# Block 0 of the first attention prepared inside the first mixture's part of the program

## The chip, the cores and the metric

The kernel runs on one core of a Trainium2 chip. The metric is the device time of one execution in microseconds (us), the median of three runs for the kernel before.

## The reference

The input x is 4096 rows of 256 numbers (64 sequences of 64). Four stages follow each other.

1. A mixture of 8 experts with 2 shared ones: each row goes to the 2 experts with the highest scores, and each expert is `down(leaky(x gate) * (x up))`. The shared experts see every row.
2. Self attention over each sequence, 16 heads of 16, with a relative position bias, and x added to the result.
3. A second attention with layer norms, 16 heads of 64, one shared key and value head and a bias.
4. A mixture of 64 experts, 8 for each row, and the residual.

What the change touches is the beginning of stage 2:

```python
q = jnp.einsum('bsd,ed->bse', hidden_states, Wq)   # hidden_states: the result of stage 1
k = jnp.einsum('bsd,ed->bse', hidden_states, Wk)
v = jnp.einsum('bsd,ed->bse', hidden_states, Wv)
scores = q k^T / sqrt(16) + bias;  out = softmax(scores) v;  x = x + out Wo
```

## The kernel before

The program has three parts, each a block with one instruction stream for each engine, and all engines meet at the end of a part: `first_experts` (stage 1), `attentions` (stages 2 and 3) and `slot_experts` (stage 4). The rows are 32 tiles of 128, in 8 blocks (NB) of 4 tiles (TPB). `acc` in the on-chip memory holds all rows. `wide` is one large buffer in which the parts put their own tiles over each other.

The first mixture works on sorted rows: each expert's rows lie in slots, and 20 groups (NG1) of four 128-row blocks are loaded, multiplied and scattered. Its loop runs over n up to NG1 + 3, as a pipeline: at step n PE transposes the rows of group n, multiplies group n - 1 with gate and up, transposes the hidden values of n - 2 (line 582) and multiplies those of n - 3 with down (lines 441 to 443). ACT (line 672) and DVE (line 858) each scale two of the four results into `ys`, and GpSimd (POOL) scatters the four blocks of a group to `y1_rows` in the device memory by indirect DMA (line 431). SP loads the scattered rows of the first half back, and DVE adds them to `acc` (`add_rows`, lines 765 and 766, which count `added1`). The rows of the second half are added later, in first attention.

First attention (`attention1`) takes 35 slots, one for each tile and three to finish. A block of 4 tiles needs eight preparations, which the kernel calls items: 0 and 1 transpose the block's rows into hT (line 1021), 2 and 3 make the keys kT, 4 and 5 the queries qT (line 1026), 6 and 7 the values (line 1032). ACT copies out the results of items 0 and 2 to 6 (lines 1127, 1130, 1133 and 1140), DVE those of 1 and 7 (lines 1188 and 1196). Items 6 and 7 are spread by four copies each into `vbd`, a buffer of zeros with the values of two heads side by side. POOL clears vbd (line 992). For the keys, POOL's `keys_apart` (line 974) multiplies kT with `own2`, a mask of two columns, into `kpd`, where each head has its own lines; own2 comes from six small instructions (lines 955 to 967). The items of block b + 1 are done in the slots of block b, by the list SLOT_ITEMS. Those of block 0 are done ahead of the slots, at the start of the part, all eight in a row.

In slot n, PE makes the scores of tile n (line 1046), DVE adds the bias (line 1202) and takes the maxima, POOL subtracts them, ACT takes the exponential, DVE sums, POOL normalizes, PE transposes (line 1056) and multiplies with the values (line 1072) and with wo (line 1080), and DVE adds x. PE's scores wait for `kpd_ready` and for `item_out` of the queries. All orders are written out by hand, engine by engine, and the loops are unrolled.

`item_out` counts the items that were copied out, in order, and `item_ps` those that PE finished. `item_bank` gives the bank of the accumulator memory (PSUM) that an item writes: banks 1 to 7 and then 0 for the eight items of block 0, and bank 1 for all later ones.

The start of first attention on PE and the order of POOL's start:

```python
pe.wait_ge(a1_in, 64)
for k in range(ITEMS):
    item(k)
...
for w in range(YR):
    pool.wait_ge(y1_out[w], returned(w, NG1))
pool.memset(wide[:, 4096:8192], 0.0).then_inc(v_zero, 1)
keys_apart(0, 0)
keys_apart(0, 1)
```

## Time and profile before

| | us |
|---|---|
| median of 3 runs | 1688.45 |
| lowest and highest run | 1686.02, 1695.77 |
| the profiled execution | 1695.35 |
| its span in the profile | 1693.6 |
| first mixture, until the last matmul | 249 |
| from there to the start of first attention | 19 |
| first attention | from 268 to about 550 |
| second attention | to about 1195 |
| last mixture | from 1204.5 to the end |

The profile was taken of one execution, and its rows are in microseconds from the start of the span. A row of the view in order of time has the start, the duration, the engine, the line of the kernel, the operation, what is written and read, the number of instructions merged into the row, and in brackets how long the engine stood idle before it and what released it. PE is the matrix engine and PEld its weight loads; matmuls overlap, so a row of many matmuls ends later than the next may start. "issue" is idle time for which the profile shows nothing that was waited for.

### The profile page before, as it was taken

To read this page: it belongs to the slowest core of one execution; us is meant where nothing else is said; L and a number is where in the kernel's file an instruction comes from. 1 tells how busy PE (TensorE), PEld (TensorE's weight loads), DVE (VectorE), ACT (ScalarE), POOL (GpSimd) and SP (SyncE) were. 2 spreads that over 40 slices of the span, in tenths; PEclk is the share of its full clock that TensorE was granted. 3 is DMA by queue.
4 is the path that set the end of the run, shared out by engine and by line. 5 is a ranking of instruction groups with operands and counts; after the bars stand their busy time and mean duration, and the time that the engine had idled before them with its cause. 6 is when DMAs were issued, how large, how long until landed. Compare 5 with 4: busy or idle time off the path is not lost. (4 is left out here: it accounts for less than half of the span.)

```text
span 1693.6 us, 34678 instructions
## 1 busy us (share of the span) xinstructions
PE 1378.7 (81%) x11604; PEld 1100.1 (65%) x11605; DVE 1130.8 (67%) x2697; ACT 815.9 (48%) x1587; POOL 977.3 (58%) x922
## 2 busy tenths in 40 slices
PE   5979985778887799999999999870398888888781
PEld 3768972555554577777777777650387778778771
DVE  6665772898775546879788797882144456666666
ACT  3334541444452355656657566441266654555551
POOL 4577674655653111365474654777277776666674
PEclk9989996999999899999999999985699998999996
DMA  9987562599871000011121211287666688888875
GB/s 288 311 239 221 169 210 59 160 270 269 246 221 52 27 1 2 33 70 55 48 83 42 80 53 49 78 293 203 192 193 188 201 277 264 272 274 275 265 218 194
DMA packets 193524, 281.23 MB, mean 166 GB/s; under 512 B 28515, under 2 KB 160240, under 8 KB 190582
## 3 DMA queue, kind: packets, MB, share of 16 engines
q1 hardware_dynamic: 145446, 155.12, 32.2%
q0 software_dynamic: 34560, 84.30, 13.9%
q10 hardware_dynamic: 13392, 40.11, 7.3%
q8 instruction: 81, 1.33, 0.3%
q14 instruction: 45, 0.37, 0.1%
HBM read 137.66 MB, written 152.25 MB: 171 GB/s over the span
## 5 line engine op out<-in xcount | busy, mean ns | idle before, releaser
L2364 POOL DMA_INDIRECT y_rows<-se_ys,se_yidx x320 | 318.3, 995 | 160.1 <-issue 123.5
L1524 POOL DMA_INDIRECT x_slots<-wide,a_sidx x256 | 258.0, 1008 | 76.3 <-issue 70.7
L1511 POOL TENSOR_TENSOR flat<-flat,a_rs 128x512 f32<-128x512 f32 x64 | 69.9, 1093 | 239.9 <-DVE a_rs L2006 239.5
L2405 PE MATMUL ps<-ident,se_xs 128*128 128x128 f32 x640 | 91.9, 291 | 127.4 <-DMA se_xs<-x_slots 112.2
L2416 PE MATMUL ps<-se_xsT,se_up 128*128 128x128 f32 x1280 | 172.9, 293 | 0.0
L2405 PEld LDWEIGHTS ps<-ident,se_xs 128*128 128x128 f32 x640 | 77.0, 149 | 147.3 <-issue 140.3
L2416 PEld LDWEIGHTS ps<-se_xsT,se_up 128*128 128x128 f32 x1280 | 167.2, 211 | 0.1
L2512 DVE TENSOR_SCALAR se_ys<-ps,se_tail 128x256 f32<-128x256 f32 x160 | 70.1, 480 | 131.7 <-DMA y_rows<-se_ys,se_yidx 103.9
L2438 ACT COPY se_up<-w_up 128x256 f32 x320 | 106.0, 402 | 102.1 <-issue 100.6
L2390 PE MATMUL ps<-wide,se_hT 128*128 x640 | 152.3, 381 | 3.1 <-DVE se_hT L2503 3.0
L2390 PEld LDWEIGHTS ps<-wide,se_hT 128*128 128x128 f32 x640 | 116.3, 192 | 16.4 <-issue 3.9
L1594 PE MATMUL ps<-w_up,flat 128*128 128x256 f32 x512 | 117.3, 382 | 4.5 <-ACT flat L1773 4.4
L981 POOL TENSOR_TENSOR flat<-flat,a_mx 128x1024 f32<-128x1024 f32 x32 | 60.8, 1901 | 100.8 <-DVE a_mx L1209 100.8
L1594 PEld LDWEIGHTS ps<-w_up,flat 128*128 128x128 f32 x512 | 96.8, 191 | 25.0 <-issue 6.4
L1634 PE MATMUL ps<-w_up 128*128 128x256 f32 x448 | 107.9, 389 | 3.7 <-ACT flat L1837 3.7
L431 POOL DMA_INDIRECT y_rows<-wide,e_tail_i x80 | 79.6, 995 | 31.2 <-issue 23.1
L2452 ACT ACTIVATE se_ys<-ps,se_tail 128x256 f32<-128x256 f32 x160 | 67.0, 470 | 58.7 <-DMA y_rows<-se_ys,se_yidx 47.5
L1634 PEld LDWEIGHTS ps<-w_up 128*128 128x128 f32 x448 | 82.6, 191 | 19.2 <-ACT flat L1837 5.1
L2503 DVE SCALAR_TENSOR_TENSOR se_hT<-ps,se_hT 128x512 f32<-128x512 f32 x80 | 54.9, 687 | 39.4 <-ACT se_hT L2446 38.4
L2005 DVE TENSOR_REDUCE a_rs<-flat 128x8 f32<-128x520 f32 x64 | 44.4, 694 | 54.9 <-ACT flat L1762 51.3
L1026 PE MATMUL ps<-wide 128*128 128x512 f32 x128 | 67.9, 660 | 11.0 <-DVE wide L1188 10.3
L2446 ACT ACTIVATE se_hT<-ps 128x512 f32<-128x512 f32 x80 | 47.7, 597 | 57.4 <-PE ps L2416 56.2
(363 smaller groups left out, 3463.1 us busy)
## 6 DMA issues: line engine op xcount, KB each, us to landing
x_slots<-wide SPq DMA_DIRECT2D x50, 1032.0 KB, 13.6
se_xs<-x_slots SPq DMA_DIRECT2D x80, 516.0 KB, 4.8
se_got<-y_rows ACTq DMA_DIRECT2D x56, 512.0 KB
wide<-x_slots SPq DMA_DIRECT2D x20, 516.0 KB, 5.0
e_xr<-in_x SPq DMA_DIRECT2D x16, 512.0 KB, 8.0
w_up<-in_up SPq DMA_DIRECT2D x8, 1024.0 KB, 18.2
wide<-in_down SPq DMA_DIRECT2D x5, 1024.0 KB, 10.2
y_rows<-se_ys,se_yidx POOLq DMA_INDIRECT x320
```

The source lines that it names most:

```text
L431: pool.indirect_dma_start(out=y1_rows[g // GPB], out_offset=bass.IndirectOffsetOnAxis(ap=tail_i[:, g % TR1, b:b + 1], axis=0), in_=ys[g % ...
L1026: last = pe.matmul(bank, w[:, c, m * P:(m + 1) * P], hT[:, c, :], start=(c == 0), stop=(c == C - 1))
L1511: pool.tensor_tensor(pn[:, m % 2].rearrange("p j h k -> p h j k"), sc[:, m % 2, :, :, 0:S], rs[:, m % 2].rearrange("p (h j) -> p h j", h=2 ...
L1524: pool.indirect_dma_start(out=x_slots, out_offset=bass.IndirectOffsetOnAxis(ap=sidx[:, r % 2, t, k_:k_ + 1], axis=0), in_=stage[:, t, k_, ...
L1594: last = pe.matmul(ps[:, 7, 0:D], oT[:, j, :], wo[:, j, :], start=(j == 0), stop=(j == J2 - 1))
L1634: last = pe.matmul(bank[:, a * 2 * P:(a + 1) * 2 * P], wq[:, c, (2 * jj + a) * P:(2 * jj + a + 1) * P], xT_[:, c, u * 2 * P:(u + 1) * 2 * ...
L2364: pool.indirect_dma_start(out=y_rows, out_offset=bass.IndirectOffsetOnAxis(ap=yidx[:, (w - 2) % TR, b:b + 1], axis=0), in_=ys[:, w % 2, b, ...
L2390: last = pe.matmul(y_bank(w, side)[:, (b % 2) * D:(b % 2 + 1) * D], hT[:, w % 2, b, :], w_dn[:, bass.ds(e[b], 1), :].rearrange("p o n -> p ...
L2405: last = pe.transpose(ps[:, b // 2, (b % 2 * C + c) * P:(b % 2 * C + c + 1) * P], xs[:, w % XR, b, c * P:(c + 1) * P], ident[:])
L2416: last = pe.matmul(z_bank(w - 1)[:, b * P:(b + 1) * P], up[:, (w - 1) % 2, b, c, :], xsT[:, (w - 1) % 2, b, c, :], start=(c == 0), stop=(c ...
L2438: last = act.copy(up[:, w % 2, b], w_up[:, bass.ds(e[b], 1)].rearrange("p o c m -> p (o c) m"))
L2512: last = dve.tensor_scalar(ys[:, w % 2, b, :], y_bank(w, 1)[:, (b - 2) * D:(b - 1) * D], tail[:, (w - 2) % TR, b, 1:2], None, ALU.mult)
```

## The change

The items of block 0 move from the start of first attention into the last step of the first mixture's loop and behind it. To make that possible, the definitions of kpd, qT, kT, hT, own, own2 and the four semaphores, and the functions that issue an item on PE, move ahead of `first_experts`.

- POOL: the six instructions that make own2 (`own_heads`) go to the start of the program. keys_apart(0, 0) and keys_apart(0, 1) go behind the last scatter, at the end of the mixture's part. Clearing vbd stays at the start of first attention.
- PE: items 0 and 1 are issued in the last step of the loop, ahead of the down matmuls of the last group, with a wait for `added1` to be 1. Items 2 to 7 follow the loop, with waits for the row copies and for ACT and DVE to have read banks 4 and 5. All of the eight items' PE work is in the mixture's part.
- ACT: the copy-outs of items 0 and 2 to 5 follow its loop; those of the queries wait for `y1_out[2]`, since qT takes the place of a `ys` buffer.
- DVE: the copy-out of item 1 goes behind the last `ys` and ahead of the last `add_rows`.
- In first attention there remain, for block 0, item 6 on ACT and item 7 on DVE, the spreading of the values, both behind the clearing of vbd.

Its core:

```diff
@@ POOL, first_experts
                     pool.iota(pad_i[:], pattern=[[0, 1]], base=0, channel_multiplier=-1).then_inc(made, 1)
+                    own_heads(pool)
...
+                    pool.wait_ge(own_step, 6)
+                    keys_apart(pool, 0, 0)
+                    keys_apart(pool, 0, 1)
@@ PE, first_experts
                         g = n - 3
+                        if g == NG1 - 1:
+                            pe.wait_ge(added1, 1)
+                            rows_item(pe, 0, 0, item_bank(0))
+                            rows_item(pe, 0, 1, item_bank(1))
...
+                    pe.wait_ge(a1_in, 64)
+                    pe.wait_ge(item_out, 2)
+                    keys_queries_item(pe, 2, item_bank(2))
+                    pe.wait_ge(ya_done, NB + NG1)
+                    keys_queries_item(pe, 3, item_bank(3))
+                    pe.wait_ge(yb_done, NG1)
+                    keys_queries_item(pe, 4, item_bank(4))
+                    keys_queries_item(pe, 5, item_bank(5))
+                    values_item(pe, 0, item_bank(6))
+                    values_item(pe, 1, item_bank(7))
@@ ACT, first_experts
+                    act.wait_ge(item_ps, 1)
+                    act.copy(hT[:, 0, :], item_bank(0)).then_inc(item_out, 1)
+                    for c in range(C):
+                        act.wait_ge(item_ps, 3 + c)
+                        act.copy(kT[:, c, :], item_bank(2 + c)).then_inc(item_out, 1)
+                    act.wait_ge(y1_out[2], returned(2, NG1))
+                    for c in range(C):
+                        act.wait_ge(item_ps, 5 + c)
+                        act.activation(qT[:, 0, c, :], item_bank(4 + c), ACT.Copy, scale=DK1 ** -0.5).then_inc(item_out, 1)
@@ DVE, first_experts
+                        if g == NG1 - 1:
+                            dve.wait_ge(item_ps, 2)
+                            dve.tensor_copy(hT[:, 1, :], item_bank(1)).then_inc(item_out, 1)
                         if NG1 - 1 <= n:
                             add_rows(n - (NG1 - 1))
@@ POOL, attention1
                 pool.memset(wide[:, 4096:8192], 0.0).then_inc(v_zero, 1)
-                keys_apart(0, 0)
-                keys_apart(0, 1)
                 later.pool_constants(pool)
@@ PE, attention1
-                pe.wait_ge(a1_in, 64)
-                for k in range(ITEMS):
-                    item(k)
@@ ACT, attention1
-                for k in range(ITEMS):
-                    item(k)
+                item(6)
@@ DVE, attention1
-                for k in range(ITEMS):
-                    item(k)
+                item(7)
                 later.dve_constants(dve)
```

## Rows read from the trace of the kernel before

**Rows 1.** The page, busy time of each engine with its share of the span

```profile
PE 1378.7 (81%) x11604; PEld 1100.1 (65%) x11605; DVE 1130.8 (67%) x2697; ACT 815.9 (48%) x1587; POOL 977.3 (58%) x922
```

**Rows 2.** Busy time by stretch; columns: stretch, length, five engines, granted clock, DMA share, GB/s

```profile
249.00:268.00 19.00, 0.00 (x0) 0.00 (x0) 4.40 (x5) 0.76 (x2) 9.19 (x9) 0.60 0.25 88
...
287.00:550.00 263.00, 211.57 (x2690) 141.88 (x2690) 207.12 (x304) 111.70 (x170) 148.48 (x80) 0.94 0.68 197
```

**Rows 3.** In order of time, the end of the first mixture

```profile
239.60 1.22 DVE L766 TENSOR_TENSOR acc<-acc,e_xr 128x1024 f32<-128x1024 f32 x1
...
247.13 0.38 PE L441 MATMUL ps<-e_wh,e_hh 128*128 x1 [1.72 <-DVE e_hl L851]
...
248.92 0.84 ACT L672 ACTIVATE wide<-ps,e_tail_w 128x256 f32<-128x256 f32 x2 [2.62 <-PE ps L443]
...
250.08 0.87 DVE L858 TENSOR_SCALAR wide<-ps,e_tail_w 128x256 f32<-128x256 f32 x2
...
253.36 1.23 DVE L766 TENSOR_TENSOR acc<-acc,e_xr 128x1024 f32<-128x1024 f32 x1
...
258.36 0.98 POOL L431 DMA_INDIRECT y_rows<-wide,e_tail_i  x1 [0.30 <-issue]
259.64 0.98 POOL L431 DMA_INDIRECT y_rows<-wide,e_tail_i  x1 [0.30 <-issue]
```

**Rows 4.** In order of time, the start of first attention

```profile
268.14 0.10 POOL L955 MEMSET a_own<- 128x8 f32 x1 [7.52 <-POOLq L192]
...
269.66 3.51 POOL L992 MEMSET wide<- 128x4096 f32 x1
270.16 0.69 DVE L1188 COPY wide<-ps 128x512 f32<-128x512 f32 x1 [15.58 <-PE ps L1021]
...
275.39 1.90 POOL L974 TENSOR_TENSOR wide<-wide,a_own 128x1024 f32<-128x1024 f32 x1 [2.22 <-ACT wide L1130]
...
282.75 1.50 ACT L1140 COPY wide<-ps 64x256 f32<-64x256 f32 x4 [1.13 <-PE ps L1032]
...
284.48 1.73 DVE L1196 COPY wide<-ps 64x256 f32<-64x256 f32 x4 [13.62 <-PE ps L1032]
...
286.81 1.23 DVE L1202 TENSOR_TENSOR flat<-ps,wide 128x1024 f32<-128x1024 f32 x1
```

**Rows 5.** PE in order of time, block 0's keys, queries and values, and a later item

```profile
270.91 10.08 PE L1026 MATMUL ps<-wide 128*128 128x512 f32 x16 [0.79 <-DVE wide L1188]
280.82 3.62 PE L1032 MATMUL ps<-wide 128*128 128x256 f32 x16
...
326.27 1.99 PE L1026 MATMUL ps<-wide 128*128 128x512 f32 x4
328.10 1.03 PE L1056 MATMUL ps<-ident,flat 128*128 128x128 f32 x8
```

**Rows 6.** In order of time, the meeting behind second attention

```profile
1194.07 0.96 POOL L1524 DMA_INDIRECT x_slots<-wide,a_sidx  x1 [0.30 <-issue]
1204.55 0.25 SPq L2343 DMA_DIRECT2D se_be_row<-block_expert  x1
```

**Rows 7.** POOL in order of time, its first weights in the first mixture

```profile
14.18 4.56 POOL L395 TENSOR_TENSOR e_wl<-wide,e_wh 128x768 fp32r<-128x768 f32 x2 [11.12 <-ACT e_wh L602]
```

**Rows 8.** Busy time by stretch, where the granted clock (third column from the end) changes

```profile
248.00:250.00 2.00, 0.88 (x7) 0.67 (x6) 1.97 (x2) 0.84 (x2) 1.55 (x2) 1.00 0.93 305
...
252.00:253.00 1.00, 0.00 (x0) 0.00 (x0) 0.90 (x1) 0.00 (x0) 0.69 (x2) 0.98 0.26 98
...
276.00:277.00 1.00, 1.00 (x3) 0.38 (x2) 0.00 (x0) 0.00 (x0) 1.00 (x1) 0.57 0.17 9
...
290.00:291.00 1.00, 1.00 (x2) 0.53 (x3) 0.00 (x0) 0.00 (x0) 1.00 (x1) 0.76 0.03 0
```

**Rows 9.** The long idle stretch of PE: in order of time, and DMA queues from 306 to 311

```profile
310.04 1.12 PE L1046 MATMUL ps<-wide 32*64 32x128 f32 x20 [4.96 <-issue]
...
311.20 1.22 DVE L1202 TENSOR_TENSOR flat<-ps,wide 128x1024 f32<-128x1024 f32 x1 [3.43 <-PE ps L1046]
...
q8 instruction: 1, 0.02, 1.3%
```

More of the change, by code:

```diff
@@ new lines, in build, with item_bank, rows_item @@
+        own, own2 = sb("own", [P, 8]), sb("own2", [P, 2])
+        own_step = sem("own_step")
+        item_ps, item_out, kpd_ready, s_ps = sem("item_ps"), sem("item_out"), sem("kpd_ready"), sem("a1_s_ps")
+        def item_bank(k):
+            return ps[:, (1, 2, 3, 4, 5, 6, 7, 0)[k] if k < ITEMS else 1, :]
+        def rows_item(pe, b, c, bank):
+            for t in range(TPB):
+                last = pe.transpose(bank[:, t * P:(t + 1) * P], acc[:, b * TPB + t, c * P:(c + 1) * P], ident[:])
+            last.then_inc(item_ps, 1)
@@ new lines, in keys_queries_item, with values_item @@
+        def keys_queries_item(pe, i, bank):
+            w, m = (wk, wk, wq, wq)[i - 2], i % 2
+            for c in range(C):
+                last = pe.matmul(bank, w[:, c, m * P:(m + 1) * P], hT[:, c, :], start=(c == 0), stop=(c == C - 1))
+            last.then_inc(item_ps, 1)
+        def values_item(pe, pair, bank):
+            for a in range(2):
+                t = 2 * pair + a
+                for c in range(C):
+                    last = pe.matmul(bank[:, a * D:(a + 1) * D], hT[:, c, t * P:(t + 1) * P], wv[:, c, :],
+                                     start=(c == 0), stop=(c == C - 1))
+            last.then_inc(item_ps, 1)
@@ new lines, in own_heads @@
+        def own_heads(pool):
+            pool.memset(own[:], 1.0).then_inc(own_step, 1)
+            pool.wait_ge(own_step, 1)
+            pool.affine_select(out=own[:], in_=own[:], compare_op=ALU.is_ge, fill=0.0, base=0,
+                               pattern=[[-DK1, 8]], channel_multiplier=1).then_inc(own_step, 1)
+            pool.wait_ge(own_step, 2)
+            pool.affine_select(out=own[:], in_=own[:], compare_op=ALU.is_ge, fill=0.0, base=DK1 - 1,
+                               pattern=[[DK1, 8]], channel_multiplier=-1).then_inc(own_step, 1)
+            pool.wait_ge(own_step, 3)
+            pool.tensor_tensor(own2[:], own[:, 0:2], own[:, 2:4], ALU.add).then_inc(own_step, 1)
+            pool.wait_ge(own_step, 4)
+            pool.tensor_tensor(own2[:], own2[:], own[:, 4:6], ALU.add).then_inc(own_step, 1)
+            pool.wait_ge(own_step, 5)
+            pool.tensor_tensor(own2[:], own2[:], own[:, 6:8], ALU.add).then_inc(own_step, 1)
@@ L188, in first_experts, with keys_apart @@
+        def keys_apart(pool, b, c):
+            pool.wait_ge(item_out, b * ITEMS + 3 + c)
+            wait(pool, s_ps, (b - 1) * TPB)
+            kk = kT[:, c, :].rearrange("p (s k) -> p s k", s=SPB)
+            pool.tensor_tensor(kpd[:, b % 2, c], kk.unsqueeze(2).to_broadcast([P, SPB, 2, S]),
+                               own2[:].unsqueeze(1).unsqueeze(3).to_broadcast([P, SPB, 2, S]),
+                               ALU.mult).then_inc(kpd_ready, 1)
         def first_experts():
@@ L875, in attention1 @@
             PAIRS, RG = H1 // 2, 4
-            kpd = wide[:, 0:4096].rearrange("p (b c s h k) -> p b c s h k", b=2, c=C, s=SPB, h=2)
             vbd = wide[:, 4096:8192].rearrange("p (b t j s h d) -> p b t j s h d", b=2, t=TPB, j=PAIRS, s=2, h=2)
-            at = A1_FREE
-            def part(n):
-                nonlocal at
-                at += n
-                assert at <= E2 * D
-                return wide[:, at - n:at]
-            qT = part(2 * C * BT).rearrange("p (b c n) -> p b c n", b=2, c=C)
-            kT = part(C * BT).rearrange("p (c n) -> p c n", c=C)
-            hT = part(C * BT).rearrange("p (c n) -> p c n", c=C)
-            own = sb("own", [P, 8])
-            own2 = sb("own2", [P, 2])
             sc = flat[:, 0:4096].rearrange("p (w h k) -> p w h k", w=TPB, h=H1)
@@ L921, in live @@
                 return 0 <= n < NT
-            def item_bank(k):
-                return ps[:, (1, 2, 3, 4, 5, 6, 7, 0)[k] if k < ITEMS else 1, :]
             RETURNED_FROM = 2
@@ L999, in slot @@
                     if t in (1, 2) and b + 1 < NB:
-                        keys_apart(b + 1, t - 1)
+                        keys_apart(pool, b + 1, t - 1)
                     if live(n):
@@ L1012, in item @@
                     b, i = k // ITEMS, k % ITEMS
-                    wait(pe, item_out, k if k >= ITEMS else 2 if k >= 2 else 0)
+                    pe.wait_ge(item_out, k)
                     bank = item_bank(k)
                     if k >= LATER:
-                        last = later.item_pe(pe, k - LATER, ps[:, 1, :])
+                        later.item_pe(pe, k - LATER, ps[:, 1, :]).then_inc(item_ps, 1)
                     elif i < 2:
@@ L1019, in item @@
                             pe.wait_ge(added1, b + 1 if b < 4 else 4 + 2 * (b - 3) * TPB)
-                        for t in range(TPB):
-                            last = pe.transpose(bank[:, t * P:(t + 1) * P],
-                                                acc[:, b * TPB + t, i * P:(i + 1) * P], ident[:])
+                        rows_item(pe, b, i, bank)
                     elif i < 6:
-                        w, m = (wk, wk, wq, wq)[i - 2], i % 2
-                        for c in range(C):
-                            last = pe.matmul(bank, w[:, c, m * P:(m + 1) * P], hT[:, c, :],
-                                             start=(c == 0), stop=(c == C - 1))
-                    else:
-                        for a in range(2):
-                            t = 2 * (i - 6) + a
-                            for c in range(C):
-                                last = pe.matmul(bank[:, a * D:(a + 1) * D], hT[:, c, t * P:(t + 1) * P],
-                                                 wv[:, c, :], start=(c == 0), stop=(c == C - 1))
-                    last.then_inc(item_ps, 1)
+                        keys_queries_item(pe, i, bank)
+                    else:
+                        values_item(pe, i - 6, bank)
                 def scores(n):
```

43 lines of the change are left out of this document (16 added, 27 removed).

## The prediction

> **What bounds the kernel now.** I read the page first. TensorE (PE) is busy for 81% of the span, an average over stages with different limits [rows 1]. So I asked for the busy time by stage. The 263 us of first attention keep PE at 212 us, which is near its limit. The 19 us just ahead of it, from 249 to 268, hold no PE instruction at all [rows 2]. Then I read both ends of that hole in order of time.
>
> The first mixture ends like this. PE's last matmuls (block group 19) start at 247.13, after 1.72 us in which PE waited for VectorE (DVE) to write the low halves of the hidden values. ScalarE (ACT) and DVE scale the results until 249.76 and 250.95. DVE then waits for a transfer and adds the last returned rows until 254.59. GpSimd (POOL) is behind all of them: it issues the scatters of y one after another, about 1.29 us apart, and the last one ends at 260.62 [rows 3]. Each part of the program ends in a meeting of all engines, and the next part begins 7.52 us after POOL's last instruction, at 268.14 on every engine [rows 4]. The meeting is therefore set by POOL.
>
> First attention then starts cold. PE prepares block 0: the rows, the second half of them copied out by DVE at 270.16, keys and queries from 270.91 (16 records), values from 280.82 (16 records) [rows 5]. ACT spreads the first half of the values at 282.75 and DVE the second half at 284.48, until 286.21. Only then does DVE add the bias to the first scores, at 286.81 [rows 4]. From there on each tile waits for the one before, so whatever is saved ahead of 286.81 should move everything behind it. I take 286.81 as the landmark: it stands 18.67 us after the start of the part.
>
> **What the change removes behind the meeting.** Rows, keys, queries and the two keys_apart leave this stretch, as do the six small POOL instructions that make own2 (269.66 minus 268.14 is 1.52 us; the two keys_apart take 1.90 us each, the first at 275.39). What must still happen there is the clearing of vbd on POOL (3.51 us), because that memory holds buffers of the mixture, then ACT's four copies (1.50), then DVE's four (1.73), then DVE's constants. With the hand-over times between engines as they are (0.07 to 0.23 us each), and the clearing starting about 0.05 us after the start, this is 0.05 + 3.51 + 0.07 + 1.50 + 0.23 + 1.73 = 7.1 us, and 0.6 us more (286.81 minus 286.21) to the first bias addition: 7.7 us after the start instead of 18.67. That is a gain of 11.0 us. Scores of tile 0 run on PE during the clearing and are hidden by it [rows 4].
>
> **What it adds ahead of the meeting.** (a) POOL: two keys_apart of 1.90 us after the last scatter. Their keys are there: PE starts them when the rows are copied, about 251.7, and needs 1.83 us an item at the full clock [rows 5], so the second is copied by about 256, ahead of 260.62. POOL then ends at about 260.62 + 3.9 = 264.5. Nothing in this trace shows a POOL computation between the last scatter and the meeting. The two ends are: the 7.52 us count from POOL's last instruction, whatever it is (+3.9 us), or they are a settling of the scatters, which runs on beneath the spreading (+0). At the other meeting of the trace the last scatter ends at 1195.03 and SP issues at 1204.55, a gap of 9.52 us [rows 6]. There, real data had to land; here, the last blocks are mostly padding. So about 2 us may belong to landing and 7.5 us look like a fixed price that begins when the last engine arrives. I take +3.9 us and keep 0 for the range.
>
> (b) PE: eight transposes fit into the 1.72 us ahead of 247.13 in which PE stands still; the rows they need are added by 240.82. They cost nothing; were they late, the y of group 19 would be late by under 1 us, and POOL has a queue of scatters ahead of it. The copies of the rows go to ACT after 249.76 and to DVE after 250.95; DVE's takes 0.69 us, so it is the last and ends at 251.65, and ACT's, of the same size, is done well before [rows 3, 4]. DVE's copy fits ahead of its last row addition, which waits for a transfer anyway. Then four items of 1.83 us and 3.55 us of values: PE ends at 251.7 + 7.3 + 3.55 = 262.6 at the full clock, ahead of POOL's 264.5. ACT's extra copies follow PE's items and end before 260; its wait for y1_out[2] is for group 17, whose last scatter is the ninth from the end and so ends about 250 (259.64 less 8 times 1.29 is 249.3), with nothing else queued behind it than the query copies. (c) own_heads at the start of the program: 1.5 us at most, in a stretch where POOL waits 11.12 us for its first input [rows 7]. Nothing. (d) SP has no new transfer; its start moves with the meeting, 3.9 us later, while DVE reaches its first use of the loaded rows two slots on. Nothing.
>
> **The clock.** At the end of the mixture the granted clock is 1.00. It falls to 0.50 at about 253, PE having stood still since 249, and in first attention it stays there from 268.1 until about 276.8, 8.7 us of work; it falls again near 290.5, after the sparse stretch around DVE's copies [rows 8]. After the change, PE is dense from 251.7 to 262.6, then idle to the start and nearly idle for 7 us more, so the level at the landmark will be 0.50 (1.2 GHz) where it was 1.00 (2.4 GHz). What runs there until it rises is one to two slots of preparations and scores. In the trace those ran partly at 0.50 already (from 290.5). I price the difference at +1.0 us, bounds 0 and +2.5: at half clock an item takes 1.83 us more, and one item or less lies on the way of the next scores.
>
> **Sum.** -11.0 + 3.9 + 1.0 = -6.1 us. The profiled execution took 1695.35 us around its span of 1693.6; it would become 1689.2. It stands 6.9 us above the median of the three runs, 1688.45. The hole is in every run, so I apply the sum to the median: 1682.3 us.
>
> **A stall that may or may not stay.** In slot 4, PE stands still for 4.96 us in the middle of the score matmuls, with "issue" as the cause, and one 16 KB packet of the instruction queue moves in that stretch [rows 9]. DVE waited 3.43 us for these scores. PE would now be some 11 us earlier against SP's transfers at that place and 80 recorded instructions (8, 16 and 16 matmuls with their weight loads) fewer lie between the start of the part and it. A stall of this kind could be missed, met, or moved. I leave it in.
> The Trainium skill, page "Runtime: NRT & Kernel Launch", section "Instruction fetch mechanics", says that instructions are fetched in 16 KiB blocks ahead of time, that crossing a block is mostly hidden, and that a taken branch out of the window must wait for a fetch. By the second half the fixed part of the meeting is paid after the last arrival, which would give the sum above; by the first half the 4.96 us should not have been there, and would not be there after the change, for a sum near -9.5 us. The packet size agrees with the row; the stall speaks against "hidden".
>
> **Rivals.**
> 1. The stall goes (17%). For: less DMA traffic at that moment, another distance from the start. Against: nothing in the change touches fetching. -6.1 - 3.4 = -9.5 us, 1679.
> 2. The meeting hides the spreading (13%). For: only scatters were last at both meetings. Against: the even 7.5 us. T0 stays 268.14: -11.0 + 1.0 = -10.0 us, 1678.5. Together with rival 1, 1675.
> 3. PE arrives last (12%), the case that ends slower. If the clock falls at 253 and does not return, four items and the values take twice 10.85 us: PE ends at 251.7 + 21.7 = 273.4 instead of 262.6, the part starts at 280.9, the bias addition at 288.6 instead of 286.81, and with the clock term the kernel is 2.8 us slower: 1691.2. It decides against the change from the point where PE ends after about 270.6. If it comes back after 8.7 us of work, as in first attention, PE ends near 266.3 (1.26 us at the full clock, 7.4 at half, 5.9 at the full one) and 1.8 us of the gain go. Against: from 248 to 250 PE was busy for 0.88 of 2 us and kept 1.00 [rows 8], and now its pause is 2.7 us where it was 19.
> 4. The gain is absorbed later (5%): 1688. For: SP's transfers fill much of first attention's time. Against: no engine there waits for a transfer that starts at a fixed time.
> 5. A new fetch stall or another lasting loss of over 8.4 us (3%).
> The change can't fail to do what it says: the moved instructions are unrolled in a fixed order.
>
> **How the numbers follow.** The forecast (50%) has its own range of 1680 to 1685. The full range takes in rivals 1 and 2 together and rival 3: 1675 to 1691.5; what is left out is most of rival 5 and scatter of the median. A measurement of this kernel can tell about 0.5%, which is 8.4 us: 1680.0 and 1696.9. Faster by more: rivals 1 and 2 and the quick edge of the forecast, 0.35. Slower by more: rival 5 and a worse form of 3, 0.05. Within: 0.60.
>
> **What would show it.** L974 twice between the last scatter and the meeting, on POOL; start of the part 7.5 us behind them, near 272; bias addition (L1202's successor) 7.7 us after the start, near 279.8. PE's last matmul of values near 262.6 with a granted clock of 1.00. Wrong if the start stays at 268 (rival 2), if PE's values end after 265 (rival 3), or if the landmark moves by 7 us and the end does not (rival 4).

## The result and the profile after

| | before | after |
|---|---|---|
| median, us | 1687.18 (20 runs) | 1683.34 (20 runs) |
| lowest and highest run, us | 1678.76, 1699.61 | 1674.26, 1691.45 |
| span of the profiled execution, us | 1693.6 | 1682.6 |

The ratio of after to before is 0.9959 with a 95% interval of 0.9939 to 0.9979, some 7 us less; the medians differ by 3.8 us. The forecast was -6.1 us, or 1682.3 us. The kernel is faster by 0.4%: the interval stays below 1, though the size is under the 0.5% that the prediction took a measurement to be able to tell. The forecast was taken off the median of three runs, 1688.45, and the median of 20 is 1.3 us lower; so the 1683.3 owes its closeness to 1682.3 in part to chance, and the places in the trace say more than the medians.

The page of after, busy time of each engine, answers to [rows 1]. The counts of instructions are the same, and PE is busy for 10 us less:

```profile
PE 1368.7 (81%) x11604; PEld 1090.4 (65%) x11605; DVE 1127.8 (67%) x2697; ACT 815.6 (48%) x1587; POOL 979.7 (58%) x922
```

Busy time by stretch, the two stretches that answer to [rows 2] (columns: stretch, length, PE, PEld, DVE, ACT, POOL, granted clock, DMA share, GB/s). The hole now holds 11.00 us of PE, and first attention is what it was: 212.53 us of PE in 263.

```profile
250.00:266.00 16.00, 11.00 (x31) 5.84 (x29) 1.84 (x2) 2.37 (x4) 10.18 (x8) 0.93 0.07 24
277.00:540.00 263.00, 212.53 (x2694) 142.50 (x2692) 206.69 (x304) 112.15 (x171) 149.47 (x80) 0.94 0.71 197
```

In order of time, the end of the mixture and the start of first attention (columns as in [rows 3]). In this kernel L491 is the scatter, L243 keys_apart, L207, L213 and L220 the items on PE, L1040 the clearing, L1172 and L1227 the spreading, L1082 the scores and L1233 the bias addition:

```profile
242.30 1.04 PE L207 MATMUL ps<-ident,acc 128*128 128x128 f32 x8
...
244.18 0.38 PE L504 MATMUL ps<-e_wh,e_hh 128*128 x1 [0.84 <-DVE e_hl L939]
...
248.74 8.81 PE L213 MATMUL ps<-wide 128*128 128x512 f32 x16 [2.81 <-DVE wide L951]
...
256.94 0.98 POOL L491 DMA_INDIRECT y_rows<-wide,e_tail_i  x1 [0.30 <-issue]
257.39 3.62 PE L220 MATMUL ps<-wide 128*128 128x256 f32 x16
257.93 3.78 POOL L243 TENSOR_TENSOR wide<-wide,own 128x1024 f32<-128x1024 f32 x2
...
269.34 3.51 POOL L1040 MEMSET wide<- 128x4096 f32 x1 [7.62 <-POOLq L251]
...
272.94 1.50 ACT L1172 COPY wide<-ps 64x256 f32<-64x256 f32 x4 [14.75 <-POOL wide L1040]
...
274.57 1.73 DVE L1227 COPY wide<-ps 64x256 f32<-64x256 f32 x4 [22.70 <-ACT wide L1172]
...
276.90 1.23 DVE L1233 TENSOR_TENSOR flat<-ps,wide 128x1024 f32<-128x1024 f32 x1
```

Everything that was to move has moved. SP's first transfer of the part starts at 269.24, and the other engines with it. The last scatter ends at 257.92, the part starts 11.32 us later (before: 7.52), and the bias addition stands 7.66 us behind the start (before: 18.67). From last scatter to bias addition it is 18.98 us where it was 26.19.

Of the 11.0 us between the two profiled spans, 2.7 us are the mixture, whose last scatter fell earlier in this execution though none of its work was taken away; 7.2 us are the change; and some 1.2 us lie in first attention. The seventh bias addition comes 46.7 us after the first, where it was 48.2, and the last one 247.0 us, where it was 248.2. That last part is chance: in two more traces of the same kernel (after_again and pad128, below) the seventh comes at 50.7 and 51.3 and the last at 251.7 and 251.9. Up to the end of second attention the gain is carried: its last scatter, at 1194.07 before [rows 6], comes 11.03 us earlier. At the meeting behind it 1.4 us are lost (10.91 us from the end of the last scatter to SP's first transfer, 9.52 before), and the last mixture is as much shorter. The two rows in this kernel:

```profile
1183.04 0.96 POOL L1554 DMA_INDIRECT x_slots<-wide,a_sidx  x1 [0.30 <-issue]
1194.91 0.25 SPq L2373 DMA_DIRECT2D se_be_row<-block_expert  x1
```

### The profile page after: what moved, and what is told of

Same layout as the page of the kernel before. It is cut to its first block and busy times, and to the rows that moved or that the text cites. A ratio compares the mean times of both kernels' runs of the same rounds, so it can differ in the third digit from the quotient of the medians.

```text
span 1682.6 us, 34680 instructions
## 1 busy us (share of the span) xinstructions
PE 1368.7 (81%) x11604; PEld 1090.4 (65%) x11605; DVE 1127.8 (67%) x2697; ACT 815.6 (48%) x1587; POOL 979.7 (58%) x922
## 5 line engine op out<-in xcount | busy, mean ns | idle before, releaser
L2446 PE MATMUL ps<-se_xsT,se_up 128*128 128x128 f32 x1280 | 167.0, 287 | 0.0
L2446 PEld LDWEIGHTS ps<-se_xsT,se_up 128*128 128x128 f32 x1280 | 161.0, 204 | 0.1
L491 POOL DMA_INDIRECT y_rows<-wide,e_tail_i x80 | 79.9, 999 | 26.7 <-issue 22.4
L213 PE MATMUL ps<-wide 128*128 128x512 f32 x128 | 66.6, 649 | 12.1 <-DVE wide L1219 8.5
```

The source lines that it names most:

```text
L491: pool.indirect_dma_start(out=y1_rows[g // GPB], out_offset=bass.IndirectOffsetOnAxis(ap=tail_i[:, g % TR1, b:b + 1], axis=0), in_=ys[g % ...
L2446: last = pe.matmul(z_bank(w - 1)[:, b * P:(b + 1) * P], up[:, (w - 1) % 2, b, c, :], xsT[:, (w - 1) % 2, b, c, :], start=(c == 0), stop=(c ...
```

## Experiments

In all of them "last scatter" is the end of the mixture's last scatter on POOL, "start" is SP's first transfer of first attention, and "landmark" is the first bias addition. The last scatter ended between 254.9 and 263.8 in these traces, whatever the kernel, so places are told from these and not from the start of the span. keys_behind, pe_last, half_clear, warm and pad128 were run once each; of them only places in the trace are read, and no time.

### keys_behind: is the price ahead of the meeting POOL's last instruction?

The two keys_apart go back behind the meeting, behind the clearing; the rest of the change stays.

```diff
-                    pool.wait_ge(own_step, 6)
-                    keys_apart(pool, 0, 0)
-                    keys_apart(pool, 0, 1)
...
                 pool.memset(wide[:, 4096:8192], 0.0).then_inc(v_zero, 1)
+                pool.wait_ge(own_step, 6)
+                keys_apart(pool, 0, 0)
+                keys_apart(pool, 0, 1)
```

> The two keys_apart of block 0 go back behind the meeting, after the clearing of vbd; everything else stays as in the changed kernel. If the meeting is a fixed 7.5 us after the last engine's last instruction, the next part starts 7.5 us after the last scatter (11.3 in the changed kernel), the scores can only start 3.5 + 3.8 us later, and the first bias addition stands about 16.3 us after the last scatter instead of 19.0. If the spreading ahead of the meeting was hidden in part by a settling of the scatters, the first bias addition comes less than 2 us earlier, or later than 19.0.

In order of time; the last scatter ends at 261.15:

```profile
268.66 0.37 SPq L1005 DMA_DIRECT2D flat<-in_x  x1
...
272.23 3.76 POOL L243 TENSOR_TENSOR wide<-wide,own 128x1024 f32<-128x1024 f32 x2
...
277.24 0.11 DVE L1944 MEMSET a_free<- 128x64 f32 x1 [1.52 <-POOL a_blk_i L1521]
...
277.87 1.22 DVE L1233 TENSOR_TENSOR flat<-ps,wide 128x1024 f32<-128x1024 f32 x1
```

The start is back at 7.51 us after the last scatter, and 3.81 us were the two keys_apart. The meeting doesn't hide POOL's work: rival 2 is out. The landmark is 9.21 us after the start instead of 7.66, because the constant of second attention that POOL makes behind the clearing now comes behind the two keys_apart as well, and DVE waits 1.52 us for it; but it is 16.72 after the last scatter instead of 18.98. POOL's work cost 3.8 us ahead of the meeting and only 1.55 behind it, where the clearing and the spreading cover the rest.

### pe_last: what does an engine cost that arrives last?

PE computes the values three more times, so that it arrives after POOL. The repeats change nothing in the result.

```diff
+                    for again in range(3):
+                        for t in range(TPB):
+                            for c in range(C):
+                                pe.matmul(item_bank(6 + t // 2)[:, t % 2 * D:(t % 2 + 1) * D], hT[:, c, t * P:(t + 1) * P],
+                                          wv[:, c, :], start=(c == 0), stop=(c == C - 1))
                     values_item(pe, 0, item_bank(6))
```

> TensorE computes block 0's values three more times ahead of the meeting (the repeats are overwritten with the same numbers), so that it ends about 10.6 us later, near 13.7 us after the last scatter, well behind GpSimd (3.8 us after it). If the meeting costs 7.5 us after whoever comes last, the next part starts near 21.2 us after the last scatter. If the 7.5 us are mostly GpSimd's own (its queue of scatters settling), it starts 2 to 4 us after TensorE's end, near 16 to 18. The kernel is slower than the changed one by 10 or by 5 to 6 us.

In order of time:

```profile
260.04 3.80 POOL L243 TENSOR_TENSOR wide<-wide,own 128x1024 f32<-128x1024 f32 x2
268.87 3.62 PE L220 MATMUL ps<-wide 128*128 128x256 f32 x16
272.77 0.37 SPq L1013 DMA_DIRECT2D flat<-in_x  x1
```

PE ends at 272.49 and the part starts 0.28 us later, while POOL had ended at 263.84, 8.93 us ahead. That is less than either of the two prices that were expected. The 7.5 us therefore belong to POOL and run beside PE's work; PE's own late arrival costs 0.3 us and not 7.5. This is what rival 3 had wrong: PE would have had to end after about 269 in the changed kernel to cost anything at all.

### half_clear: what follows the clearing

The clearing goes in two halves, block 0's half first. ACT and DVE both wait for that half alone and no longer for each other, so they spread the values of block 0 side by side.

```diff
-                pool.memset(wide[:, 4096:8192], 0.0).then_inc(v_zero, 1)
+                pool.memset(wide[:, 4096:6144], 0.0).then_inc(v_zero, 1)
+                pool.memset(wide[:, 6144:8192], 0.0).then_inc(v_zero, 1)
...
-                        if b == 0:
-                            act.wait_ge(v_zero, 1)
+                        if b < 2:
+                            act.wait_ge(v_zero, b + 1)
...
-                        if b == 0:
-                            dve.wait_ge(v_zero, 1)
-                            dve.wait_ge(item_out, k)
+                        if b < 2:
+                            dve.wait_ge(v_zero, b + 1)
```

> The clearing of vbd is split: the half of block 0 first (about 1.8 us instead of 3.5), and ACT and DVE spread their halves of the values at the same time instead of one after the other. If the way from the start of the part to the first bias addition is clearing, ACT's copies, DVE's copies and the constants in a row, it falls from 7.7 to 1.8 + 1.75 + 0.7 = 4.3 us, and the kernel gains 3.4 us. If the scores of tile 0 at half clock or the constants are next, it stays above 5 us.

```profile
277.19 0.11 DVE L1944 MEMSET a_free<- 128x64 f32 x1 [1.17 <-POOL a_blk_i L1521]
...
277.82 1.23 DVE L1233 TENSOR_TENSOR flat<-ps,wide 128x1024 f32<-128x1024 f32 x1
```

With the start at 272.29 the landmark is 5.53 us behind it. That is 2.1 us less than in after and 1.2 more than expected: DVE was done with the spreading at 276.03 and then waited 1.17 us for a constant of second attention that POOL makes behind the clearing. The 0.6 us that the prediction had put down to "DVE's constants" depend on POOL as soon as the spreading gets shorter.

### warm: the price of the clock

28 transposes, whose results nothing reads, keep PE busy behind tile 0's scores.

```diff
                 def slot(n, items):
                     if live(n):
                         scores(n)
+                    if n == 0:
+                        for i in range(28):
+                            pe.transpose(ps[:, 1, i % 4 * P:(i % 4 + 1) * P], acc[:, i % 4, 0:P], ident[:])
```

> 28 transposes into a free bank, of which nothing is used, fill TensorE's idle time between the scores of tile 0 and the first rows of block 1. If the half clock there costs time, as the prediction priced with 1.0 us, the granted clock is 1.00 from about 278 on instead of 284 and the second bias addition comes 6.3 us after the first instead of 7.3. If what bounds these slots is elsewhere, the distance stays within 0.3 us of 7.3.

From the landmark to the next bias addition it took 7.43 us, and 7.31 in after: no gain. The rows on PE tell why. First before, then after, then this kernel: the second transposes of block 1 and its first keys item.

```profile
287.59 0.66 PE L1021 MATMUL ps<-ident,acc 128*128 128x128 f32 x4 [0.68 <-ACT wide L1127]
289.94 3.25 PE L1026 MATMUL ps<-wide 128*128 128x512 f32 x4 [1.69 <-DVE wide L1188]
```

```profile
278.15 1.11 PE L207 MATMUL ps<-ident,acc 128*128 128x128 f32 x4 [0.68 <-ACT wide L1159]
280.05 3.43 PE L213 MATMUL ps<-wide 128*128 128x512 f32 x4 [0.79 <-DVE wide L1219]
```

```profile
275.70 0.66 PE L207 MATMUL ps<-ident,acc 128*128 128x128 f32 x4 [0.68 <-ACT wide L1162]
278.05 3.56 PE L213 MATMUL ps<-wide 128*128 128x512 f32 x4 [1.69 <-DVE wide L1222]
```

The transposes take 0.66 us at 2.4 GHz and 1.11 at 1.2 GHz, but the item behind them waits for a copy by DVE: the wait shrinks from 1.69 to 0.79 us as they grow. And the item itself, 1.99 us at the full clock, ran mostly at the low one in before too, at 3.25 us against 3.43. So the whole difference on the path is about 0.2 us. This run doesn't show the price of an item that is at the full clock before and at the low one after, for in none of the three was it at the full one.

### keys_dve: the keys on another engine

DVE takes the two keys_apart over from POOL, ahead of the meeting.

```diff
-                    pool.wait_ge(own_step, 6)
-                    keys_apart(pool, 0, 0)
-                    keys_apart(pool, 0, 1)
...
+                    dve.wait_ge(own_step, 6)
+                    keys_apart(dve, 0, 0)
+                    keys_apart(dve, 0, 1)
```

> VectorE, which is idle there, spreads the keys of block 0 ahead of the meeting (two instructions of about 1.2 us, done before the last scatter ends), and GpSimd goes from its last scatter straight to the meeting. If GpSimd's last instruction of any kind starts the 7.5 us, the next part starts 7.5 us after the last scatter and the first bias addition stands 15.2 us after it (19.0 in the changed kernel), a gain of 3.8 us over the changed kernel and about 11 us (0.65%) over the one before. If the spreading on GpSimd had been hidden by something else, nothing is gained over the changed kernel.

The start is 7.51 us and the landmark 15.17 us after the last scatter, 3.8 less than in after. The ratio is 0.9956 [0.9925, 0.9987], median 1681.79: in time this is not told apart from after (0.9959, and 0.9964 in its repeat), so the 3.8 us are shown at the landmark only. In the profiled execution 2.4 us are lost again until the seventh bias addition (49.15 us after the landmark, 46.71 in after).

### all_ahead: what can be had at this place

Everything of block 0 goes ahead of the meeting: DVE clears block 0's half of vbd as soon as the mixture's buffers beneath it were scattered and takes the two keys_apart, ACT and DVE spread the values there. POOL clears the other half behind the meeting, and DVE's constants move to slot 1.

```diff
+                    dve.wait_ge(y1_out[0], returned(0, NG1))
+                    dve.memset(wide[:, 4096:6144], 0.0).then_inc(v0_zero, 1)
+                    dve.wait_ge(own_step, 6)
+                    keys_apart(dve, 0, 0)
+                    keys_apart(dve, 0, 1)
+                    dve.wait_ge(v0_zero, 1)
+                    dve.wait_ge(item_ps, 8)
+                    for dst, src in value_parts(0, 1):
+                        last = dve.tensor_copy(dst, src)
+                    last.then_inc(item_out, 1)
...
-                pool.memset(wide[:, 4096:8192], 0.0).then_inc(v_zero, 1)
+                pool.memset(wide[:, 6144:8192], 0.0).then_inc(v_zero, 1)
```

> Everything of block 0 is done ahead of the meeting: VectorE clears block 0's half of vbd once group 18's scatters have landed, spreads the keys and its half of the values, ScalarE spreads its half; GpSimd ends with the last scatter, and VectorE's constants of second attention move one slot on. If the 7.5 us belong to GpSimd alone, all of this (ending about 5 us after the last scatter) is hidden beneath them, the part starts 7.5 us after the last scatter, and only the scores (1.2 us at half clock) stand ahead of the first bias addition, about 9 us after the last scatter: 10 us better than the changed kernel and 17 us (1.0%) better than the one before. If the meeting costs more when VectorE and ScalarE come late, the part starts up to 5 us later.

In order of time; the last scatter ends at 258.62:

```profile
252.35 1.76 DVE L969 MEMSET wide<- 128x2048 f32 x1 [2.80 <-DMA y_rows<-wide,e_tail_i]
...
258.32 1.50 ACT L775 COPY wide<-ps 64x256 f32<-64x256 f32 x4 [1.18 <-PE ps L220]
...
260.06 1.73 DVE L976 COPY wide<-ps 64x256 f32<-64x256 f32 x4 [3.73 <-PE ps L220]
...
266.13 0.37 SPq L1031 DMA_DIRECT2D flat<-in_x  x1
...
267.65 1.23 DVE L1244 TENSOR_TENSOR flat<-ps,wide 128x1024 f32<-128x1024 f32 x1 [5.87 <-PE ps L1105]
...
295.62 0.65 PE L1131 MATMUL ps<-flat,wide 128*32 128x64 f32 x32 [4.24 <-DVE acc L1272]
...
307.78 2.08 PE L213 MATMUL ps<-wide 128*128 128x512 f32 x2 [4.58 <-issue]
```

DVE ends at 261.79, 3.2 us after POOL, and the start isn't later for it: 7.51 us after the last scatter. The landmark is 9.03 us behind the last scatter, 10 us better than in after. The ratio is 0.9914 [0.9886, 0.9942], median 1675.22. A second measurement of the same kernel:

> The same variant again, on the chip of its moved form: 0.991 of the kernel before, the first bias addition 9.0 us after the last scatter, and TensorE's stall ahead of instruction 4044 or 4300.

It gave 0.9913 [0.9883, 0.9943], median 1678.09, and a landmark at 9.03. This version beats both kernels: its median is 10.0 us below that of the changed kernel run beside it (after_again, 1685.19), 8 us by the ratios. In the traces part of the 10 us at the landmark is lost again: the seventh bias addition comes 53.0 and 50.9 us after it in the two traces, and 46.7 to 51.3 in three traces of after. The last two rows show where: a stall without a cause ("issue") in slot 5, and a wait of 4.24 us for DVE in slot 4. What they are is the question of the remaining runs.

### after_again and pad128: how steady is the stall

The changed kernel once more; then the same with 128 idle instructions meant for PE's stream, of which the built program held none, so that it is one more trace of the changed kernel.

> The changed kernel itself on the same chip as its two variants: 0.996 of the kernel before, as in its 20 runs, and the first bias addition 19.0 us after the last scatter. It is there so that the variants are compared on one chip; a distance of more than 0.5 us from 19.0 would say that the landmarks are not repeatable.

> 128 empty instructions on TensorE in its idle time after the scores of tile 0. TensorE's long stall with the cause issue has stood at the same matmul (the 13th of the scores of tile 3) in both kernels, though 80 instructions less lie between the start of the part and it. If the place is a fixed position in the instruction stream (a block of fetched instructions), it moves 128 instructions ahead, into tile 2 or 3's earlier work, or, if that block is passed without a stall, 128 instructions behind it. If it is a matter of time or of the transfers, it stays within a microsecond at the same time after the start of the part (26 us).

The repeat gave 0.9964 [0.9936, 0.9993]. In both the landmark is 18.98 us after the last scatter. PE's stall in the scores of tile 3, in order of time in after, the repeat and the third trace:

```profile
299.09 0.65 PE L1082 MATMUL ps<-wide 32*64 32x128 f32 x20 [3.95 <-issue]
```

```profile
302.03 1.12 PE L1082 MATMUL ps<-wide 32*64 32x128 f32 x20 [6.39 <-issue]
```

```profile
303.66 1.12 PE L1082 MATMUL ps<-wide 32*64 32x128 f32 x20 [7.14 <-issue]
```

In all of after it is the only idle time of PE over 1.5 us that the view in order of time puts down to issue. It is always ahead of the same 20 matmuls, and its length varies from 3.95 to 7.14 us in one and the same kernel. These 3.2 us are most of the 4.6 us by which the seventh bias addition moves, from 46.7 to 51.3 us after the landmark; and 4.6 us are two thirds of the change's gain.

In the program as built, this place is instruction 4044 of PE's stream in after, half_clear, keys_behind and keys_dve and 4043 in before (4.96 us, [rows 9]). In warm, pe_last, all_ahead and its repeat the stall stood at 4299 or 4300. These places are 256 instructions apart, so it sits where one stretch of 256 ends, at one such place or the next.

### ahead_moved: can the place be chosen

44 tiny matmuls of 32 x 32 by one column, whose result nothing reads, are added on PE ahead of the meeting to all_ahead, which shifts the later instructions by 177.

```diff
+                    pe.wait_ge(item_out, 4)
+                    for i in range(44):
+                        pe.matmul(ps[0:32, 3, 0:1], wk[0:32, 0, 0:32], wk[0:32, 0, 0:1], start=True, stop=True)
```

> The variant with everything ahead of the meeting, with 44 tiny matmuls more on TensorE behind the values (their results are not used), so that the rest of its program stands 177 instructions further from the start. In all kernels so far TensorE's long stall stood ahead of an instruction whose number in its program leaves 203 or 204 when divided by 256: number 4044 or 4300. If such a boundary is the cause, the stall now comes ahead of number 4044 again, which is in the scores of tile 2, after 8 of 32 matmuls, or ahead of 4300, just ahead of the output matmuls of tile 2, where TensorE waits 4.2 us for VectorE anyway and the stall costs little (kernel at about 1671). If it is a matter of time, it stays 37 us after the start of the part.

```profile
302.62 0.59 PE L1142 MATMUL ps<-wide 128*128 128x256 f32 x1 [9.85 <-issue]
...
303.81 1.08 PE L1134 MATMUL ps<-flat,wide 128*32 128x64 f32 x32 [0.61 <-DVE acc L1275]
```

The stall went to the boundary where it was wanted, at 4299, one matmul ahead of PE's wait for DVE, and that wait shrank from 4.24 to 0.61 us. But the stall took 9.85 us there, for a ratio of 0.9928 [0.99, 0.9956] and no gain over all_ahead. Its place follows the count of instructions, its length does not.

### after_late and late_singles: what the stall waits for

In the stretch ahead of it, nothing moves in the profile's DMA view but very small packets. The DMA queues of after from 280 to 290, and SP in order of time (in before and all_ahead the stall comes 5 to 12 us behind the dense stretch of small packets, with other loads under way as well: in all_ahead from 303 to 305 at 265 GB/s, 123 of 370 packets under 512 B):

```profile
DMA packets 1096, 0.00 MB, mean 0 GB/s; under 512 B 1096, under 2 KB 1096, under 8 KB 1096
```

```profile
284.45 9.22 SPq L1480 DMA_DIRECT2D a_vnull<-in_cond  x2
```

These are loads of single values for second attention (null bias, null key, null value), nine DMAs whose elements are 2 or 4 bytes. From about 278 to 292 they move some 110 packets a microsecond at a DMA share of 0.05, 0.8 of one of the 16 DMA engines. In these two kernels, one made from after and one from all_ahead, they are issued with block 3's residual rows, 110 us later; a small negation on ACT that needs them moves back too. PE's instructions stay what they are.

```diff
                     if b == 0:
                         later.load(sp)
+                    if b == 3:
+                        later.load.single(sp)
...
+                    if n == 5 * TPB:
+                        later.load.negated(act)
```

> The changed kernel, with the loads of single values for the second attention (the null bias, the null key and the null value, nine DMAs whose elements are 2 or 4 bytes) issued with block 3's residual rows instead of at the part's start, and ScalarE's negation of the null value three blocks later. Nothing is left out. Theory A: PE's 4 to 7 us without work ahead of scores tile 3 or 4 is an instruction fetch that waits behind these small transfers on one DMA engine; without them the stall is gone or under 2 us, the sixth later bias addition comes 42 to 43.5 us after the first instead of 46.7 to 51.3, and the kernel is 3 to 6 us faster than the changed one (ratio to before about 0.993). Theory B: the fetch is late for another reason (the blocks' distance from the part's start, or the loads of rows and weights that stay); the stall stays at 3 to 7 us and so does the time (0.996).

> The same move of the small loads, on top of the version that makes all preparations of block 0 ahead of the meeting. Theory A: the stall at the sixth slot (4.6 and 2.9 us in the two looks) is gone or under 1.5 us, PE's wait for DVE's constants stays, and the kernel is 2 to 5 us faster than that version (ratio to before about 0.989). Theory B: the stall stays, ratio 0.9915.

In order of time, after_late:

```profile
306.08 0.81 PE L1110 MATMUL ps<-flat,wide 128*32 128x64 f32 x32 [4.26 <-DVE acc L1265]
```

```profile
382.03 11.33 SPq L1488 DMA_DIRECT2D w_up<-in_cond  x2
...
393.40 5.10 SPq L1492 DMA_DIRECT2D a_vnull<-in_cond  x2
398.55 0.45 SPq L1494 DMA_DIRECT2D a_vminus<-in_cond  x1
...
403.28 0.64 PE L1110 MATMUL ps<-flat,wide 128*32 128x64 f32 x11 [10.05 <-issue]
...
414.90 0.63 PE L207 MATMUL ps<-ident,acc 128*128 128x128 f32 x4 [2.44 <-issue]
```

Its DMA queues from 393 to 403, while PE stood still:

```profile
DMA packets 1095, 0.02 MB, mean 2 GB/s; under 512 B 1094, under 2 KB 1094, under 8 KB 1094
...
q8 instruction: 1, 0.02, 0.6%
```

And late_singles:

```profile
384.91 12.04 SPq L1503 DMA_DIRECT2D a_vnull<-in_cond  x2
...
408.06 1.09 PE L207 MATMUL ps<-ident,acc 128*128 128x128 f32 x4 [9.23 <-issue]
```

The stall is gone from slots 3 to 5 of both, and stands where the small loads now are, 10.05 and 9.23 us long. Counted in PE's stream, the new places are again at the boundaries of 256 instructions, eight of them further on than in after and all_ahead; after_late has a second, shorter stall of 2.44 us at the next one. In after, after_late and late_singles the packet of the instruction queue moves 2 to 3.3 us before PE goes on (after: between 296 and 297, PE at 299.09; after_late: 400 to 401, PE at 403.28; late_singles: 405 to 406, PE at 408.06). So the cause is shown, by one trace of each of the two kernels: the next 256 instructions of PE come late because of the single-value loads. That they wait behind them in line on one DMA engine fits the rows, but no view names the engine of a packet, and it stays an inference.

What theory A expected of the time did not come. The ratios are 1.0012 [0.9984, 1.004] for after_late and 0.9975 [0.9948, 1.0003] for late_singles, each 0.5 to 0.6% worse than the kernel it was made from. Two things were missed. The stall met later is longer than the one avoided: the last bias addition of after_late comes 259.1 us after the landmark, and 247.0 to 251.9 in the three traces of after; some 9.7 us of delay appear at the 16th tile, just behind the stall. And the one avoided in after was worth little. Without it PE waits 4.26 us for DVE in slot 4, as at 337.47 and 369.14 in the next blocks (3.79 us each); the stall one slot ahead covered that wait. The seventh bias addition is 45.6 us behind the landmark without the stall, and 46.7 to 51.3 with it. In all_ahead, whose stall stands behind that wait and isn't covered by it, more was avoided: the seventh bias addition of late_singles is 46.0 us behind the landmark, against 53.0 and 50.9. The start of first attention was the better place for these loads. For late_singles the 4.0 us of the same kind (last bias addition 256.7 us after the landmark, against 252.7) leave about 6 of the 10 us between the medians' ratios unexplained; its mixture happened to end 5 us later in the profiled execution, and whether that is chance stays open.

## Why the prediction was right, and where it was not

- **Behind the meeting: 7.7 us instead of 18.67.** Measured 7.66, and again so in six more traces of kernels that left this stretch as it was (7.65 to 7.66). The terms (3.51, 1.50, 1.73, the hand-overs and 0.6 to the bias addition) stand in the rows one by one.
- **POOL's two keys_apart, +3.9 us.** Measured 3.8 (11.32 less 7.52; 3.78 in the row). The choice between the two ends was right, and keys_behind shows that it is POOL's last instruction, a scatter or a computation, from which the 7.5 us count. The other step of that argument is weaker than it looked. The prediction took 7.5 us for a fixed price and the 9.52 us of the second meeting for the same price and some landing of data. Behind second attention POOL is again the last engine, by at least 6 us, in all 14 traces, and the distance there goes from 7.75 to 10.91 us; what makes it vary is not shown.
- **PE's rows in the pause, at no cost.** The eight transposes start at 242.30, and PE still waits 0.84 us behind them for DVE's low halves (row 244.18).
- **PE ends ahead of POOL.** 262.6 was expected, 2.0 us after the last scatter; it was 3.1 us after it, at 261.01, against POOL's end at 261.71. The step that failed is the clock. The prediction said that a pause of 2.7 us would leave the granted clock at 1.00. The pause was 2.81 us, and the clock fell. In before it had stayed at 1.00 for 4.1 us after PE's last matmul of the mixture; here it fell 2.9 us after it, so the length of a pause alone does not tell (busy time by stretch, granted clock third from the end):

```profile
248.00:250.00 2.00, 1.26 (x2) 0.74 (x3) 1.21 (x2) 0.00 (x0) 1.39 (x3) 0.71 0.74 277
250.00:252.00 2.00, 2.00 (x3) 0.68 (x2) 1.84 (x2) 0.00 (x0) 1.70 (x2) 0.50 0.18 66
252.00:254.00 2.00, 2.00 (x6) 0.86 (x5) 0.00 (x0) 0.59 (x1) 1.70 (x2) 0.93 0.35 124
```

  It was back after about 3 us. PE's items took 12.27 us, from 248.74 to 261.01, where 10.85 were expected; they had started 0.3 us earlier than expected, so PE ended 1.1 us late against the last scatter, and POOL's end covered that.
- **The clock at the landmark, +1.0 us.** The level was right, 0.50 until 283, and the price wrong: 0 to 0.2 us. The transposes' extra time is covered by a wait for DVE, and the item on the path had run at the low clock before the change as well. The range of 0 to 2.5 held it.
- **The sum.** -7.2 us from last scatter to landmark against -7.1 expected without the clock, and -7 by the ratio. With the clock term the forecast was 1 us too small.
- **Rival 1, the stall goes.** It stayed, at the same matmul. The section of the prediction that left it in was right for a reason it did not have: the loads that make the fetch late sit at the start of the part and move with it. Its price was too high as well. 3.4 us were assumed from DVE's wait; without the stall the seventh bias addition is 45.6 us behind the landmark against 48.2 in before, 2.6 us, the rest being taken by the wait in slot 4.
- **Rival 2, the meeting hides the spreading.** Refuted by the 11.32 us and by keys_behind.
- **Rival 3, PE last.** Its mechanism exists (the clock did fall), but its price was wrong: it added 7.5 us to the last engine's arrival, whichever it is, and pe_last shows 0.3 us for PE. Had PE ended at 273.4, as the rival had it, the part would have started near 273.7 instead of 280.9, against 272.0 in the forecast: 1.7 us of the gain lost and no case slower than before.
- **Rivals 4 and 5.** The gain was not absorbed: 11.03 us at the last scatter of second attention, 7.2 of them the change. No new stall over 1.5 us came, and the old one's length (3.95 to 7.14 us) lies around the 4.96 us of before.

The Trainium skill, page "Runtime: NRT & Kernel Launch", section "Instruction fetch mechanics", as cited in the prediction, calls the crossing of a block mostly hidden. In after no other idle time of PE over 1.5 us is put down to issue, so that holds for all crossings but one, in the stretch of the single-value loads; there it cost 4 to 7 us, and 9 to 10 us where the loads were moved to.

## What to carry to other kernels

Ahead of a meeting of all engines, ask which engine's exit sets it: work put on that engine costs its full time, and work on another is free up to that engine's slack. Here POOL set it, PE had some 7 us, and DVE's 3.2 us were free. Behind the meeting, follow each handed-over buffer: of the 7.66 us that this change left there, 6.1 could still be moved ahead, and that made the fastest version. And look at what very small transfers sit beside: they moved no data worth naming and held up the instructions of another engine.

## What the runs showed of the hardware

- At the end of the first mixture the next part starts 7.50 to 7.53 us after POOL's last instruction, whether that is a scatter or a computation, in 13 of the 14 traces. In the other, pe_last, PE arrives 8.65 us after POOL's last instruction and the part starts 0.28 us later; DVE's end 3.2 us after POOL's, in all_ahead, has no effect. At the end of second attention the same distance varies from 7.75 to 10.91 us.
- PE stood still for over 1.5 us, with no cause that the profile shows, once in each of 13 traces and twice in after_late: for 2.44 to 10.05 us, always at places that are whole multiples of 256 instructions apart (to within one instruction), in the stretch of the single-value loads or up to 12 us behind its dense part; in three executions of one kernel the length differed by up to 3.2 us.
- Of PE's clock: a pause of 2.81 us was followed by 1.2 GHz from about 249 to 252, and denser work by 2.4 GHz again, sooner than the 8.7 us that it took at the start of first attention in before.
